# Expert blocks on one Trainium2 core: gate and up products in two parts, down product and turned rows reordered

### What is the reference?

```python
def _L1_ffn_ref(hidden_states, gate_w, expert_bias, shared_gate_w, shared_up_w, shared_down_w, experts_gate_up, experts_down):
    ...
    scores = jax.nn.sigmoid(router_logits)
    _, selected = jax.lax.top_k(scores + expert_bias[None, :], K)          # K = 2 of E = 16
    top_scores = jnp.take_along_axis(scores, selected, axis=1)
    top_scores = top_scores / (top_scores.sum(-1, keepdims=True) + 1e-20)
    ...
    for e in range(E):
        gu = x @ experts_gate_up[e]                                        # [T, 256] @ [256, 256]
        g, u = jnp.split(gu, 2, axis=-1)
        routed = routed + comb[:, e:e + 1] * (jax.nn.silu(g) * u @ experts_down[e])
    return (shared + routed).reshape(b, s, h)
```

### Which lines change?

In each round TensorE now does the gate and up products in two parts of one matmul each, with the turn of the hidden values of block b-1 and the turn of the rows of block b+2 between them, and after the second part the down product of block b-1, where it was b-2. There is one round fewer. ScalarE copies the turned rows of block b+2 before the result of block b-1. VectorE, GpSimd and SyncE have their programs unchanged.

```diff
-            def gateup(self, pe, b, cell):
-                pe.wait_ge(s_mx, b + 1)
-                if b >= 2:
-                    pe.wait_ge(s_mh, b - 1)
-                for k in range(KD):
-                    last = nc.tensor.matmul(bank[2 + b % 2][:, 0:2 * P], xgT[b % 2][:, k, :],
-                                            cells[:, bass.ds(cell + k * 2 * P, 2 * P)],
-                                            start=(k == 0), stop=(k == KD - 1))
-                last.then_inc(s_mgu, 1)
+            def gateup(self, pe, b, cell, k):
+                if k == 0:
+                    pe.wait_ge(s_mx, b + 1)
+                    if b >= 2:
+                        pe.wait_ge(s_mh, b - 1)
+                last = nc.tensor.matmul(bank[2 + b % 2][:, 0:2 * P], xgT[b % 2][:, k, :],
+                                        cells[:, bass.ds(cell + k * 2 * P, 2 * P)],
+                                        start=(k == 0), stop=(k == KD - 1))
+                if k == KD - 1:
+                    last.then_inc(s_mgu, 1)
...
-                for b in range(NBLK + 2):
+                for b in range(NBLK + 1):
                     if b < NBLK:
-                        self.gateup(pe, b, cell[b])
-                    if 1 <= b <= NBLK:
+                        self.gateup(pe, b, cell[b], 0)
+                    if b >= 1:
                         self.turn_hidden(pe, b - 1)
-                    if b >= 2:
-                        self.down(pe, b - 2, cell[b - 2])
+                    if b + 2 < NBLK:
+                        self.turn(pe, b + 2)
+                    if b < NBLK:
+                        self.gateup(pe, b, cell[b], 1)
+                    if b >= 1:
+                        self.down(pe, b - 1, cell[b - 1])
                     if b % 4 == 3 and b + 1 < NBLK:
                         cell.update(self.values(mybir.EngineType.PE, cell_at, b + 1, (E1 - 1) * CELL))
-                    if b + 2 < NBLK:
-                        self.turn(pe, b + 2)
...
-                for b in range(NBLK + 2):
+                for b in range(NBLK + 1):
                     if b < NBLK:
                         self.act_silu(act, b)
-                    if b >= 2:
-                        self.act_y(act, b - 2)
                     if b + 2 < NBLK:
                         self.act_turned(act, b + 2)
+                    if b >= 1:
+                        self.act_y(act, b - 1)
```

### Where does the old version spend its time?

One profiled execution on the slowest core, in us unless ns is written; L12 is line 12 of the kernel. 1 busy time (PEld: TensorE's weight loads), 2 busy tenths in 40 slices (PEclk: granted clock), 3 DMA queues, 4 the chain that ended last, 5 costly groups with the idle time before them and its releaser, 6 DMA issues.

```text
span 560.5 us, 9048 instructions
## 1 busy us (share of the span) xinstructions
PE 516.6 (92%) x2830; PEld 393.5 (70%) x2830; DVE 416.2 (74%) x1106; ACT 306.9 (55%) x766; POOL 152.8 (27%) x152
## 2 busy tenths in 40 slices
PE   6888899998988998789999999999999997799986
PEld 3766688776877885457777777777776775578874
DVE  5998789976677668888888888888887874544322
ACT  3744554424645533477777777776767653055541
POOL 0042357756345721000000000010000006435560
PEclk9959999999999999899999999999999987699997
DMA  8668512222413239781918090908004602334426
GB/s 257 196 188 289 189 57 85 86 84 57 141 58 85 85 91 194 151 168 37 162 31 172 24 178 18 184 14 162 0 2 181 282 1 85 104 85 124 131 70 225
DMA packets 40280, 66.34 MB, mean 118 GB/s; under 512 B 4323, under 2 KB 30637, under 8 KB 39984
## 3 DMA queue, kind: packets, MB, share of 16 engines
q1 hardware_dynamic: 37984, 61.62, 41.9%
q0 software_dynamic: 2256, 4.21, 2.4%
HBM read 39.40 MB, written 28.39 MB: 121 GB/s over the span
## 4 chain that ended last, share of the span: by engine, by line
PE 62%; DVE 19%; issue 4%; ACT 4%; DMA 4%; SPq 3%; POOL 2%; another core or an unknown queue 1%; POOLq 0%; DVEq 0%
PE bank L1522 9%; PE bank L792 8%; PE bank L1593 5%; PE bank L1580 5%; PE bank L1542 5%; PE bank L1569 4%; PE bank L826 3%; PE bank L1559 3%; PE bank L995 3%; PE bank L1560 2%; DMA att_w_raw<-folds 2%; PE bank L1546 2%; POOL y_rows L950 2%; DVE xn L355 2%; SPq L1323 2%
## 5 line engine op out<-in xcount | busy, mean ns | idle before, releaser
L1743 ACT ACTIVATE silu<-bank,negm 128x256 f32<-128x256 f32 x128 | 59.2, 471 | 10.2 <-DVE negm L2018 10.2
L1394 POOL TENSOR_TENSOR att_w_l<-att_w_raw,att_w_h 128x384 fp32r<-128x384 f32 x16 | 16.7, 1044 | 147.6 <-ACT att_w_h L1772 147.6
L2018 DVE TENSOR_REDUCE negm<-bank 128x2 f32<-128x512 f32 x64 | 43.8, 685 | 13.4 <-PE bank L1560 13.0
L709 POOL TENSOR_TENSOR ffn_w_l<-ffn_raw,ffn_w_h 128x512 fp32r<-128x512 f32 x30 | 39.6, 1320 | 47.4 <-ACT ffn_w_h L721 47.2
L733 ACT ACTIVATE hid_h<-hid 128x512 fp32r<-128x512 f32 x28 | 17.7, 631 | 54.8 <-DVE hid L748 49.2
L1559 PE MATMUL bank<-ks_h,qs 128*128 128x256 f32 x128 | 40.6, 340 | 4.7 <-DVE qs L2012 2.5
L1756 ACT ACTIVATE probsT<-bank 128x512 f32<-128x512 f32 x64 | 38.0, 593 | 12.6 <-PE bank L1569 11.2
L1750 ACT ACTIVATE hid<-silu,rden 128x256 f32<-128x256 f32 x55 | 27.8, 506 | 23.2 <-DVE rden L2023 23.2
L1569 PE MATMUL bank<-ident,hid 128*128 128x128 f32 x256 | 39.0, 275 | 1.6 <-ACT probsT L1756 0.8
L792 PE MATMUL bank<-xT_h,ffn_w_h 128*128 128x512 f32 x120 | 39.9, 414 | 0.0
L950 POOL DMA_INDIRECT y_rows<-moe_y,route_rows x31 | 30.1, 972 | 32.3 <-issue 17.4
(11 more groups left out here) (247 smaller groups left out, 1329.6 us busy)
## 6 DMA issues: line engine op xcount, KB each, us to landing
xn_slots<-blank SPq DMA_DIRECT2D x8, 2056.0 KB, 14.1
ffn_raw<-in_w_ffn SPq DMA_DIRECT2D x30, 256.0 KB, 2.7
pair_w<-in_pair_w SPq DMA_DIRECT2D x8, 768.0 KB, 5.3
moe_w<-in_w_moe SPq DMA_DIRECT2D x1, 6144.0 KB, 18.2
folds<-att_w_raw SPq DMA_DIRECT2D x6, 704.0 KB, 7.2
moe_x<-xn_slots SPq DMA_DIRECT2D x31, 128.5 KB
ffn_raw<-in_w_ffn SPq DMA_DIRECT2D x30, 128.0 KB, 2.4
att_w_raw<-folds SPq DMA_DIRECT2D x6, 384.0 KB, 13.6
```

What stands on the lines that cost most here:

```text
L1743: last = nc.scalar.activation(ex[u % 2][:, h, :], bank[4 + u % 2][:, h * S:(h + 1) * S], ACT.Exp, bias=negm[:, u % 2, h:h + 1], accum_out= ...
L2018: nc.vector.tensor_reduce(negm[:, u % 2, :], bank[4 + u % 2][:].rearrange("p (h n) -> p h n", h=2), AX_X, ALU.max, negate=True).then_inc(s ...
```

### How long did it take before?

| | |
|---|---|
| median of 3 runs | 565.5 us (565.31 to 567.91) |
| the profiled execution | 562.28 us, span 560.5 us |
| mean granted TensorE clock | 0.96 of full speed |
| TensorE busy, 505 to 518 us | 13.00 of 13.00 us, granted clock 1.00 |
| TensorE busy, 518 to 523 us | 4.82 of 5.00 us, granted clock 1.00 |
| TensorE busy, 523 to 545 us | 21.85 of 22.00 us, granted clock 1.00 |
| TensorE busy, 545 to 560 us | 9.34 of 15.00 us, granted clock 0.77 |

### What was predicted before the run?

TensorE was taken to bound the blocks before, and a two-round loop through the row loads after: 12 to 14.5 us more over 26 rounds, less 1.1 at the end, 11 to 13.5, giving 577 us, range 571 to 582.

### Did it help?

The kernel now needs 1.2% more time.

The changed kernel is slower: 570.98 us median of 10 runs against 564.41 us for the kernel before, measured beside it (10 runs); the ratio is 1.0119, with a 95% interval of 1.0084 to 1.0155. Some executions of either kernel are disturbed and some per cent longer, and the ratios leave them out; the first profiled execution of the changed kernel was such a one (578.12 us), so the trace read here is that of another, 568.17 us with a span of 566.3 us.

What follows compares the result with a forecast made beforehand.

Steps and rivals of the forecast that it cites:

- TensorE bounds the blocks of the kernel before: Blocks before the change: a 1.63 us round is TensorE's own work back to back, 0.87, 0.11, 0.43 and 0.22 us.
- the full rounds have nothing to gain: Full rounds: the change removes none of TensorE's work, so they gain nothing.
- the turn of the rows would wait for its load, in a loop of two rounds: Turn of block b+4, now inside round b+2: TensorE stands still for the row load, 2.1 to 2.2 us per round.
- The length of the loop: Two rounds: turn 0.22, second part 0.43, copy end 0.70, issue 0.69, landing 2.1 to 2.4; 4.15 to 4.45 us.
- the sum of issue and landing: Row load: issued 0.69 us after the row copy, landing 2.08 to 2.53 us later; copy to landing 2.8 to 3.2 us.
- The other side of the forecast: Row loads landing within 1.2 us of issue: loop does not bind, about 564.4 us, or 562; faster was given 0.03.
- a load in the kernel before was just in time: Row loads before the change: turn of block b+4 starts 3.1 us after the copy, just enough.
- the order itself costs TensorE nothing: TensorE's new order: the sum held no cost for it beyond standing still for the row loads.
- the scatters would end 1.1 us sooner: End of the kernel: each result comes a block sooner, so GpSimd's queue of scatters ends about 1.1 us sooner.
- The sum: Whole kernel: 12 to 14.5 us more over 26 rounds, less 1.1 at the end, 11 to 13.5; 577 us.

### Why the direction of the prediction was right and its size was not

**The main cause.** The kernel became slower, by 6.6 us in the medians (564.41 to 570.98 us, ratio 1.0119), because the new order needs each block's rows too soon. The load of block b+4 is let go by the row copy of block b, and that comes behind silu and the product of block b; the turn of block b+4, moved from the end of the round into its middle, then waits for the load. This loop sets the pace: two rounds took 3.91 us against 3.29 before, 50.86 us against 42.81 from the turn of block 4 to that of block 30. With VectorE's row copy moved to the start of its round in the changed kernel, and so the loads issued sooner, the stretch fell to 46.53 us and the ratio from 1.0157 (1.0070 to 1.0243) to 1.0050 (1.0023 to 1.0078), both on one chip. With the row copy one round later in the kernel before, and TensorE's old order, the ratio was 1.0148 (1.0090 to 1.0206), on another chip. So late loads alone can cost as much as the whole loss (they came somewhat later there, 54.80 us for the stretch), and taking them away removes more than half of it. The rest is a cost of the new order itself, told below.

**That TensorE bounds the blocks of the kernel before, and that the full rounds have nothing to gain: right.** There its products stood back to back, 0.87, 0.11, 0.43 and 0.22 us in a round of 1.63. No variant of the new order had a shorter round.

**That the turn of the rows would wait for its load, in a loop of two rounds (row copy, load, turn, second part of gate and up, silu and product, next row copy): right.** In the changed kernel 20 of 27 turns start within 0.06 us of the landing.

**The length of the loop, 4.15 to 4.45 us: too long; it measured 3.91.** The step that failed is the sum of issue and landing. The prediction took 0.69 us from the end of the copy to the issue, and added 2.1 to 2.4 us of landing. But the two rows overlap: the 2.08 us of the first load in the chain are counted from the start of the issue, at 493.66, only 0.22 us after its copy ended at 493.44. In the steady rounds the issue's record is short and stands later, at 503.38 for the copy that ended at 502.69, and from there the load took only 1.7 us, to 505.06. Copy to landing was 2.30 us for the first load and 2.37 us for this one, and 2.3 us in the median of 27 loads, not 2.8 to 3.2; the row of 2.53 us was a late load. In the trace after, it is 0.55 us from the copy to the end of the issue and about 1.75 from there to the landing, 2.3 again. The rest of the loop is as forecast or longer: the turn 0.44 us (0.22 had been taken; its weights are now loaded bare, since TensorE stood waiting), the second part 0.43, silu to the end of the copy 0.70. 0.44, 0.43, 0.70, 2.3 and 0.04 us of start are 3.91 us. The other side of the forecast, loads that land within 1.2 us of the issue so that the loop does not bind, did not come: they took 1.7 us from the late record of the issue. The rounding added a little as well: 4.15 to 4.45 us for two rounds, against 3.26, make 11.6 to 15.5 us over 26 rounds, which the prediction told as 12 to 14.5. The Trainium skill, DMA: Bandwidth & Descriptors, Anatomy of one DMA, puts the fixed cost of a transfer at about 2.0 us for the path through GpSimd. The loads here go through SyncE, and took 2.08 and 2.15 us from the start of a full record of the issue, for 128.5 KB.

**That a load in the kernel before was just in time: too tight.** Loads landed about 0.55 us ahead of their turns, and only two turns waited. With the copy issued sooner there the stretch fell by 0.5 us.

**That the order itself costs TensorE nothing: wrong.** It was not in the sum. With the loads out of the way (the row copy first, in the changed kernel), the 26 rounds took 46.53 us, 3.7 more than before. The down product now follows the turn of the same block's hidden values after 0.65 us of other work instead of more than a round, and VectorE's copy of those values must fit in between. Its weights load begins too late to run wholly under the product ahead of it: 0.51 us for 0.43. With only 0.43 us in between (the turn of the rows at the end of the round) it was 0.69 us, and the kernel took 568.37 us, ratio 1.0131 (1.0076 to 1.0186), without one wait for a load. The Trainium skill, TensorE: Matmul & The Clock Gate, Step-by-step: what each phase is for, says that weight loads are pulled ahead of matmuls that are still running; the traces agree where the weights are ready (one wait of 0.3 us ahead of the down product's weights in the kernel before). With the row copy first there are 31 such waits, 7.5 us in sum, and in one round the load of the weights that VectorE had just written began at 502.25, behind the end of its copy at 502.12. Every fourth round cost 0.2 to 0.3 us more, and that moved with TensorE's load of the next weight addresses. In the changed kernel these losses of order do not seem to have added to those of the loads: the loop alone comes to the measured 3.91 us, so they fell within the waits. No run shows this by itself.

**That the scatters would end 1.1 us sooner: nearly right, but not won in the whole.** From the end of the last gate and up product to the start of the last scatter it was 4.29 us before and 3.38 after, 0.9 us less. The sum counted its 26 rounds from turn to turn, though, and from the turn of block 30 to the last scatter it took 6.95 us before and 7.39 after, where 5.9 were forecast. The change put 0.87 us of products behind that turn which stood ahead of it, and the last two rounds have no turn of rows ahead of the down product, which took 0.69 us there for 0.43.

**The sum.** Forecast were 11 to 13.5 us more, 577 us; measured were 6.6 us more in the medians, and 570.98 us lies at the very lower edge of the range of 571 to 582. In the two traces the way from the first turn to the last scatter was 9.8 us longer: 1.3 us up to the turn of block 4 (with a load that took 3.15 us to land), 8.05 in the 26 rounds and 0.4 at the end. The blocks also began 3.8 us earlier in the run of the changed kernel. That part lies ahead of the changed code, and differs by several us between the runs of the other variants too, so it is luck as far as the forecast goes; what made it stays open (the granted clock from 360 to 480 us was 0.96 in that run and 0.94 in the one before). Another 1.1 us of the distance to 577 us is that the forecast started from 565.5 us, the median of 3 runs, where that of 10 is 564.41.

### What carries over to other kernels?

When work is moved to an earlier place in a loop, list for each of its inputs what lets it go, and add the whole loop: here a copy of one column, behind two other steps on VectorE, decided when a buffer came free and so the pace of all engines. Take the latency of such a loop from one fixed event to another (end of the copy to start of the turn), not from two rows whose ends may overlap. And a product whose weights another engine has just written needs work enough ahead of it to cover that engine's copy and the weights load both.

### What did the runs show of the hardware that was not expected?

- A load issued by SyncE (128.5 KB) took 2.3 us from the end of the copy that let it go to its landing, in the median, before and after the change. The row of its issue is no fixed mark: it began 0.22 us after the copy when it was 0.33 us long, and 0.69 us after it when it was 0.02 us long.
- The cost of weights that come late is graded: with 0.65 us of other work between the turned hidden values and the product that needs their copy, the product took 0.51 us, with 0.43 us of work 0.69 us, and with over a round 0.43 us.
- TensorE's own load of four addresses into its registers took 0.43 us in the median. The view of one line, in the changed kernel with the row copy first (duration least, median, most in ns; first and last start):

```profile
L962 PEldq TENSOR_LOAD <-route_cell_at x7: 331/430/860, 495.2 to 537.6; - x7
```

  In the order before no round was longer for it. In the new one, with the row copy first, each such round was 0.2 to 0.3 us longer, at either of the two places tried, and the last of them 0.7 us.
